# Attention and an expert layer on one core: warm-up transposes, another order of work on every engine, five weight buffers, joined diagonal steps

## The chip, the core and the metric

One NeuronCore of a Trainium2 chip runs the whole kernel. The metric is device microseconds of one execution, the median of a few. TensorE (PE) does matmuls and transposes, VectorE (DVE), ScalarE (ACT) and GpSimd (POOL) work beside it, SyncE (SP) issues most transfers; each takes its instructions strictly in the order written.

## What is computed

All operands are float32. x is 2 x 1024 rows of 256.

```
xn  = layernorm(x)
q,k,v = xn @ Wq[h]+bq, xn @ Wk[h]+bk, xn @ Wv[h]+bv      # 16 heads of 16
y   = softmax(causal(q k^T / 4)) v ;  attn = y @ Wo + bo
top2 of xn @ Wr over 8 experts, weights = softmax of the two logits
h   = (clip(silu(xn @ Wg[e]), +-7) * (xn @ Wu[e])) @ Wd[e]   # 256 wide
out = x + attn + sum over the two experts of weight * h
```

## The kernel before

**Attention.** It runs in 8 units (2 batches, 4 groups of 4 heads). A unit's q and k lie as bf16 parts packed in 96 rows (`packq`, `packk`), which SP loads from `qk_parts` in DRAM (L655) after the projections (L1125) were split by ACT, DVE and POOL (L810, L911, L816, L738) and stored (L642). First come 48 "naturals" (L1194), score products whose row maxima DVE takes from PSUM (L939 with the causal mask and a read of the accumulator, L942 without). The negated maxima go through a PE transpose (L1200), a DVE copy (L966) and an SP transfer (L665, `neg_rows`) into three more rows of `packq`. Only then can the unit's "scores" run (L1213), whose exponentials ACT takes (L838) into a ring of four `probs` buffers. A step is one block of 128 keys against a half of 512 queries, 12 steps a unit; in the four diagonal steps of a half only 512, 384, 256 and 128 queries count, and POOL zeroes the upper triangle (`mask`, L776). Then PE weighs v (`weigh_v`, L1232, 8 instructions a step), and after a half ACT copies (L848), PE transposes (L1240) and DVE normalises (L977). After a batch's last unit come the output projections of its tiles (L1249, L1258). Unit 0 sends its maxima in two parts, so its first half can start early.

**Experts.** Routing runs on DVE (L1004 to L1083) with two short PE stages. Its lists give 39 tiles of 128 rows; each has a gather of rows (L752), a fetch of its weights (L762, into `WSLOTS` buffers), two PE transposes (`x`, L1265), 16 PE instructions for gate and up (L1272, in two halves `gu1` and `gu2`), tanh on ACT, `hidden` on DVE, 4 for down (L1293), a copy on ACT (L872) and a scatter (L768). After the last scatter SP loads both expert rows per token (L675), DVE adds them (L987, L989) and SP stores the output (L683).

**Order.** `make_plan` simulates all stages with planned durations and due times and lists them per engine; the program walks these lists. `PACE` gives the stretches of attention and experts, `nat_due` spreads the naturals of the next unit over the present one, and at most 3 PSUM banks of 8 hold naturals.

Of the kernel before, what the change touches and what calls it, by code (L numbers as in the profile page):

```python
# [25 lines left out]
BF16 = mybir.dt.bfloat16  # L26
I32 = mybir.dt.int32
U32 = mybir.dt.uint32
ALU = mybir.AluOpType
# [3 lines left out]
P = 128  # L33
B, T, D = 2, 1024, 256
H, HD = 16, 16
E, F = 8, 256
# [24 lines left out]
STEPS = [(c, j) for c in range(T // BANK) for j in range((c + 1) * BANK // P)]  # L61
# [10 lines left out]
LATE = NT - 4  # L72
WROW = DC * (2 * F + D)
WSLOTS = 3
# [4 lines left out]
def step_span(n):  # L79

    c, j = STEPS[n]
    t0 = max(P * j, BANK * c)
    return t0, BANK * (c + 1) - t0


def diagonal(n):
    c, j = STEPS[n]
    return P * j >= BANK * c


def last_of_half(n):
    c, j = STEPS[n]
    return j == (c + 1) * BANK // P - 1
# [142 lines left out]
STAY = 8000  # L236
RATE = 280
SMALL = 65536
PACE = dict(attention=(40000, 415000), experts=(85000, 375000))


def make_plan():
# [8 lines left out]
    weight = [step_span(n)[1] + 100 for n in range(NS)]  # L251
# [4 lines left out]
    def nat_due(u, m):  # L256
        if u == 0:
            return 5000 if m < EARLY else 30000 + 400 * (m - EARLY)
        begin, end = due_at[NS * (u - 1)], due_at[NS * u]
        return begin + (end - begin) * 0.9 * sum(nat_weight[:m]) / sum(nat_weight)  # L260
# [5 lines left out]
    for q in range(4):  # L266
# [4 lines left out]
        job("ACT", ("ln", q), 420, [("DVE", ("ln", q))], due=2000 + q, lag=2000, size=524288)  # L271
# [4 lines left out]
    for k in range(QKS):  # L276
        b, grp, op, n = qk_tile(k)
        w = k // 2
        due = 10 * n + 6 + op if k < 4 else 15000 + 1500 * (k - 4)
# [22 lines left out]
    dve(("top",), 1200, [("ACT", ("v", NT - 1))], 20000)  # L302
    dve(("topi",), 2300, [("DVE", ("top",))], 20001)
    job("ACT", ("gates",), 216, [("DVE", ("topi",))], 20001)
    dve(("hot",), 1000, [("DVE", ("topi",))], 20002)
    pe(("route",), 1400, [("DVE", ("hot",))], 100, takes=("route",), mode="b")
    dve(("place",), 3700, [("PE", ("route",))], 20003, frees=("route",))
    for k in range(2):
        dve(("rows", k), 2300, [("DVE", ("place",))], 20004)
        dve(("tiles", k), 2950, [("DVE", ("place",))], 20004)  # L310
    pe(("list",), 2600, [("DVE", ("rows", 1)), ("DVE", ("tiles", 1))], 100, takes=("list",), mode="b")
    dve(("experts",), 1600, [("DVE", ("tiles", 1))], 20005)
    dve(("list",), 1300, [("PE", ("list",))], 20006, frees=("list",))
# [4 lines left out]
    for t in range(NT):  # L318
        job("POOL", ("residual", t), 700, [("DVE", ("bias",)), ("DVE", ("ln", 3))], 110000 + 8000 * t)

    for u in range(UNITS):
        b, g = divmod(u, G)
        for c in range(2):
# [3 lines left out]
            due = 8 + 10 * c if u == 0 else 20000 + c if u == 1 else nat_due(u, 0) - 30000 + c  # L327
            for r in range(len(RUNS)):
                job("SP", ("load", u, c, r), 900, after, due, lag=2500, size=131072)
# [7 lines left out]
    for x, (u, c0, c1) in enumerate(NEGS):  # L337
# [5 lines left out]
        job("SP", ("neg", x), 550 if c1 - c0 == 2 else 1600, [("DVE", ("neg", x))], 0, lag=2200, size=8192)  # L343

    for g in range(NS * UNITS):
        u, n = divmod(g, NS)
        c, j = STEPS[n]
        due, width = due_at[g], step_span(n)[1]
# [9 lines left out]
        if diagonal(n):  # L358
# [3 lines left out]
           ("y", u, c) if j == 0 else None, "c")  # L362
        if last_of_half(n):
            due = due_at[g + 1]
            before = (u, 0) if c else (u - 1, 1)
            after = [("PE", ("pv", g))] + ([("PE", ("y_t", *before))] if g > HALF else [])
# [7 lines left out]
            dve(("norm", u, c), 626, after, due, ("y_t", u, c))  # L374
            if u % G == G - 1:
                for t in range(TB * (u // G) + HALF * c, TB * (u // G) + HALF * (c + 1)):
                    pdue = due + 4000 * (t % HALF) if t < LATE else due
                    pe(("proj_t", t), 220, [("DVE", ("norm", u, c))], pdue, ("proj_t", t))
                    after = [("PE", ("proj_t", t)), ("PE", ("proj", t - 2)) if t >= 2 else ("PE", ("bias",))]
                    job("ACT", ("yt", t), 252, after, pdue, frees=("proj_t", t))  # L380
                    pe(("proj", t), 853, [("ACT", ("yt", t))], pdue, ("proj", t))
# [3 lines left out]
    for i in range(MAX_TILES):  # L385
# [4 lines left out]
        job("POOL", ("gather", i), 1000, after, due - 8000, lag=2000)  # L390
# [958 lines left out]
```

## Time and profile before

| | |
|---|---|
| runs | 492.13, 497.35, 497.98 us; median 497.35 |
| profiled execution | 491.57 us, its span 489.7 us |
| mean granted TensorE clock | 0.948 of 2.4 GHz |
| busy in the span | PE 89%, DVE 66%, ACT 50%, POOL 41% |
| first PE instruction | 12.78 us |

The span runs from the first to the last instruction of the profile. The launch around it is the 1.87 us between the two times. A busy PE is not PE at its peak, since the ends of matmuls are modelled.

### The profile page before, as it was taken

How to read it: one execution, taken by the hardware profiler on the slowest of the kernel's cores; microseconds unless marked ns; L12 is line 12 of the kernel's file. 1: busy time of each engine (PE TensorE's matmuls, PEld its weight loads, DVE VectorE, ACT ScalarE, POOL GpSimd, SP SyncE). 2: the span in 40 equal slices, each digit the busy share in tenths (PEclk: the TensorE clock that was granted, in tenths of full speed). 3: DMA queues.
4: the chain of work that ended last, by engine and by line, in shares of the span. 5: the costliest groups of instructions: out<-in, count | busy, mean ns of one | idle time of the engine just before them, and what ended most of it. 6: DMA issues, size and time to landing. Idle time of an engine off the chain costs nothing.

```text
span 489.7 us, 8376 instructions
## 1 busy us (share of the span) xinstructions
PE 436.2 (89%) x2791; PEld 257.6 (53%) x2791; DVE 321.9 (66%) x1007; ACT 245.4 (50%) x607; POOL 200.0 (41%) x239
## 2 busy tenths in 40 slices
PE   0996984977998998999899998999799999999996
PEld 0673631463234655666557476665556665666434
DVE  4914899769786686566744765557555676675492
ACT  0571552231555564565445642566355556565871
POOL 4410289652026055543533454335524256433210
PEclk9997986888899999999979999899979999999998
DMA  8489851481019147743963349324574354350581
GB/s 269 134 232 160 167 133 64 144 286 45 1 30 253 77 149 190 186 131 136 224 152 98 140 128 245 116 98 161 138 177 150 106 174 154 98 161 4 176 298 44
DMA packets 40374, 71.35 MB, mean 146 GB/s; under 512 B 5893, under 2 KB 30598, under 8 KB 40332
## 3 DMA queue, kind: packets, MB, share of 16 engines
q0 software_dynamic: 9360, 39.99, 25.4%
q1 hardware_dynamic: 27996, 27.54, 23.8%
q10 hardware_dynamic: 2976, 3.29, 2.1%
q8 instruction: 23, 0.38, 0.3%
q14 instruction: 19, 0.16, 0.1%
HBM read 55.85 MB, written 15.60 MB: 146 GB/s over the span
## 4 chain that ended last, share of the span: by engine, by line
PE 64%; DMA 11%; DVE 6%; POOL 6%; ACT 5%; issue 4%; SPq 2%; POOLq 0%; ACTq 0%
PE psum L1272 12%; PE psum L1232 12%; PE psum L1213 12%; PE psum L1194 11%; DMA packq<-negt 7%; PE psum L1293 6%; ACT probs L838 4%; PE psum L1258 3%; DVE psum L939 2%; PE psum L1125 2%; SPq L655 2%; POOL x L744 2%; DMA x<-in_x 2%; POOL probs L776 2%; DMA packk<-qk_parts 1%
## 5 line engine op out<-in xcount | busy, mean ns | idle before, releaser
L838 ACT ACTIVATE probs<-psum 128x512 f32<-128x512 f32 (+3 forms) x384 | 159.3, 510 | 71.4 <-PE psum L1213 70.5
L939 DVE CUSTOM_DVE_ANT_0 psum<-psum,maskrow 128x128 f32<-128x128 f32 (+3 forms) x256 | 122.1, 504 | 44.3 <-PE psum L1194 43.6
L1213 PE MATMUL psum<-packq,packk 99*128 99x512 bf16 (+3 forms) x384 | 100.2, 343 | 13.5 <-DMA packq<-negt 10.9
L1194 PE MATMUL psum<-packk,packq 96*128 96x512 bf16 (+3 forms) x384 | 99.9, 342 | 8.3 <-DMA packk<-qk_parts 5.3
L942 DVE TENSOR_REDUCE mxa<-psum 128x1 f32<-128x512 f32 x128 | 87.8, 686 | 20.3 <-PE psum L1194 20.1
L1232 PE MATMUL psum<-probs,v 128*32 128x512 f32 (+3 forms) x768 | 78.5, 502 | 8.5 <-POOL probs L776 8.0
L1272 PE MATMUL psum<-xgt,wexp 128*128 128x128 f32 x624 | 85.0, 284 | 0.0
L1272 PEld LDWEIGHTS psum<-xgt,wexp 128*128 128x128 f32 x624 | 80.8, 198 | 8.0 <-issue 5.3
L776 POOL TENSOR_SCALAR_AFFINE_SELECT probs<-probs 128x512 f32<-128x512 f32 x64 | 43.9, 689 | 93.9 <-ACT probs L838 93.5
L762 POOL DMA_INDIRECT wexp<-in_wexp,wrow x39 | 37.4, 958 | 92.5 <-PE psum L1293 87.5
L1213 PEld LDWEIGHTS psum<-packq,packk 99*128 99x128 bf16 x384 | 35.1, 100 | 69.0 <-issue 17.7
L1194 PEld LDWEIGHTS psum<-packk,packq 96*128 96x128 bf16 x384 | 36.6, 101 | 51.0 <-issue 13.4
L752 POOL DMA_INDIRECT xg<-xn_rows,token x39 | 37.7, 966 | 27.4 <-PE psum L1265 20.5
L768 POOL DMA_INDIRECT expert_rows<-yo,slots x39 | 39.8, 1021 | 17.0 <-issue 10.8
L1293 PE MATMUL psum<-wexp,hid 128*128 128x256 f32 x156 | 43.4, 403 | 0.2 <-DVE mxa L939 0.2
L1097 DVE SCALAR_TENSOR_TENSOR tanh<-tanh,psum 128x256 f32<-128x256 f32 x39 | 16.3, 418 | 35.6 <-ACT tanh L866 35.4
L872 ACT ACTIVATE yo<-psum 128x256 f32<-128x256 f32 x39 | 15.1, 387 | 43.8 <-PE psum L1293 43.7
L1293 PEld LDWEIGHTS psum<-wexp,hid 128*128 128x128 f32 x156 | 27.2, 193 | 18.3 <-issue 10.3
L1232 PEld LDWEIGHTS psum<-probs,v 128*32 128x32 f32 x768 | 18.0, 109 | 35.4 <-issue 26.7
L1125 PE MATMUL psum<-xnt,wqk 128*128 128x512 f32 x64 | 34.6, 656 | 1.0 <-DVE prod L1037 1.0
L738 POOL TENSOR_TENSOR stage<-resid,stage 128x512 bf16<-128x512 f32 x16 | 19.8, 1243 | 37.0 <-ACT stage L816 36.9
L866 ACT ACTIVATE tanh<-psum 128x256 f32<-128x256 f32 x39 | 15.1, 387 | 31.6 <-PE psum L1272 31.4
(114 smaller groups left out, 388.9 us busy)
## 6 DMA issues: line engine op xcount, KB each, us to landing
qk_parts<-stage SPq DMA_DIRECT2D x24, 256.0 KB, 3.0
stage<-expert_rows SPq DMA_DIRECT2D x16, 256.0 KB, 4.2
packq<-qk_parts SPq DMA_DIRECT2D x16, 192.0 KB, 6.7
packk<-qk_parts SPq DMA_DIRECT2D x16, 192.0 KB, 6.2
x<-in_x SPq DMA_DIRECT2D x4, 512.0 KB, 9.2
xn_rows<-probs ACTq DMA_DIRECT2D x4, 512.0 KB, 3.3
packq<-qk_parts SPq DMA_DIRECT2D x16, 128.0 KB, 6.7
packk<-qk_parts SPq DMA_DIRECT2D x16, 128.0 KB, 6.9
```

The costliest lines, as they stand in the source:

```text
L752: pool.indirect_dma_start(out=xg[:, i % 2, :], out_offset=None, in_=xn_d, in_offset=bass.IndirectOffsetOnAxis(ap=token[:, i:i + 1], axis=0))\
L768: pool.indirect_dma_start(out=z_d, out_offset=bass.IndirectOffsetOnAxis(ap=slots[:, i:i + 1], axis=0), in_=yo[:, i % 2, :], in_offset=None ...
L776: pool.affine_select(out=cols, in_=cols, compare_op=ALU.is_ge, fill=0.0, base=0, pattern=[[0, UH], [1, P]], channel_multiplier=-1).then_in ...
L838: act.activation(probs[:, g % RING, h, 0:width], psum[:, bank, 0:width], ACT.Exp, scale=SCALE)\
L939: ins = dve.tensor_tensor_reduce(out=chunk, in0=chunk, in1=maskrow[:, BANK - width:], scale=1.0, scalar=NEG, op0=ALU.add, op1=ALU.max, acc ...
L942: ins = dve.tensor_reduce(into, chunk, op=ALU.max, axis=AX.X)
L1125: return pe.matmul(psum[:, bank, :], wqk[:, op, c, P * grp:P * (grp + 1)], xnt_moe[:, c, cols], start=c == 0, stop=c == DC - 1)
L1194: pe.matmul(psum[:, bank, 0:width], packq[0:MAXROW, u % SLOTS, i // HALF, h, P * (i % HALF):P * (i % HALF + 1)], packk[0:MAXROW, u % SLOTS ...
L1213: pe.matmul(psum[:, bank, 0:width], packk[0:KROWS, u % SLOTS, j // HALF, h, P * (j % HALF):P * (j % HALF + 1)], packq[0:KROWS, u % SLOTS, ...
L1232: ins = pe.matmul(psum[32 * h:32 * h + 32, bank, t0 - BANK * c:BANK], v[:, TB * b + j, at:at + 32], probs[:, g % RING, h, 0:width], start= ...
L1272: ins = pe.matmul(psum[:, bank, P * m:P * (m + 1)], wexp[:, i % WSLOTS, at:at + P], xgt[:, i % 2, c, :], start=c == 0, stop=c == DC - 1)
L1293: ins = pe.matmul(psum[:, bank, 0:D], hid[:, i % 2, P * c:P * (c + 1)], wexp[:, i % WSLOTS, at:at + D], start=c == 0, stop=c == DC - 1)
```

## The change

- PE starts with 60 transposes of the identity into an unused bank (`warm_clock`).
- `nat_due` spreads naturals over 0.6 of a unit instead of 0.9, and the planner counts 8000 ns instead of 2200 for the transfer of the maxima, so the last natural of a unit stands further ahead of its scores.
- The stores of normalised rows (ACT) and of all but the first q and k tiles come later; the first projections after the fourth stand behind the first naturals.
- The chain that makes the list of slots, and so all experts, is due 40 us later. The additions of the bias to x on POOL (L744 before) follow the scatter of the same number.
- Five weight buffers, two of them in the space of the transposed rows, which the projections no longer read by then. `gu1` and `gu2` are one stage.
- The last two diagonal steps of a half (256 and 128 queries) are one: one activation of 384 columns, one mask of two blocks, 10 steps a unit.
- For the second batch the first half of the heads is projected after unit 5 (`half_t`, `half`, a DVE addition) and the second half at the end.

```diff
-STEPS = [(c, j) for c in range(T // BANK) for j in range((c + 1) * BANK // P)]
+STEPS = [(c, js) for c in range(T // BANK)
+         for js in [*((j,) for j in range((c + 1) * BANK // P - 2)), ((c + 1) * BANK // P - 2, (c + 1) * BANK // P - 1)]]
-LATE = NT - 4
+LATE = NT - TB
-WSLOTS = 3
+WSLOTS = 5
+OWN_WSLOTS = 3
+NEG_LAG = 8000
+SPREAD = 0.6
+WARM = 60
-PACE = dict(attention=(40000, 415000), experts=(85000, 375000))
+PACE = dict(attention=(60000, 435000), experts=(120000, 375000))
-        job("ACT", ("ln", q), 420, [("DVE", ("ln", q))], due=2000 + q, lag=2000, size=524288)
+        job("ACT", ("ln", q), 420, [("DVE", ("ln", q)), ("SP", ("load", 0, 0, 0))], due=34000 + q, lag=2000, size=524288)
...
+            def warm_clock():
+                pe.wait_ge(consts, 1)
+                for _ in range(WARM):
+                    pe.transpose(psum[:, BANKS - 1, 0:P], ident[:, :], ident[:, :])
...
+                for j, t0, width, at in step_blocks(n):
+                    ins = pe.matmul(psum[:, bank, at:at + width],
+                                    packk[0:KROWS, u % SLOTS, j // HALF, h, P * (j % HALF):P * (j % HALF + 1)],
+                                    packq[0:KROWS, u % SLOTS, c, h, t0:t0 + width], start=True, stop=True)
+                ins.then_inc(full, 1)
...
+            def transpose_first_heads(t):
+
+                if t % HALF == 0:
+                    wait_freed(pe, ("y_t", G + G // 2 - 1, t // HALF % 2))
+                bank, full = wait_room(pe, ("half_t", t))
+                pe.transpose(psum[:, bank, 0:P], y[:, t % TB, 0:P], ident[:, :]).then_inc(full, 1)
+
+            def project_first_heads(t):
+                wait_freed(pe, ("half_t", t))
+                bank, full = wait_room(pe, ("half", t))
+                pe.matmul(psum[:, bank, 0:D], yt_half[:, t % 2, :], wo[:, 0, :], start=True, stop=True).then_inc(full, 1)
```

**Place 1, PE, from the transpose of unit 3's negated maxima to its first scores.** Before, with naturals of the next unit as L1194, scores as L1213:

```order
L1200 MATMUL psum<-identb,negm 96x128
L1194 MATMUL psum<-packk,packq 128x512
L1194 MATMUL psum<-packk,packq 128x128
L1194 MATMUL psum<-packk,packq 128x256
L1232 MATMUL psum<-probs,v 32x128 x4
L1265 MATMUL psum<-ident,xg 128x128 x4
L1194 MATMUL psum<-packk,packq 128x384
L1194 MATMUL psum<-packk,packq 128x512
L1194 MATMUL psum<-packk,packq 128x128
L1240 MATMUL psum<-ident,yraw 128x128 x4
L1272 MATMUL psum<-xgt,wexp 128x128 x12
L1213 MATMUL psum<-packq,packk 128x512 x4
```

In the changed program (maxima transposed in L1252, naturals L1246, scores L1265, weighing of v L1285, experts L1332 to L1351), from the same transpose on:

```order
L1252 MATMUL psum<-identb,negm 96x128
L1265 MATMUL psum<-packq,packk 128x384 x4
L1332 MATMUL psum<-ident,xg 128x128 x4
L1285 MATMUL psum<-probs,v 32x512 x4
L1351 MATMUL psum<-wexp,hid 128x256 x2
L1342 MATMUL psum<-xgt,wexp 128x128 x16
L1351 MATMUL psum<-wexp,hid 128x256 x2
L1285 MATMUL psum<-probs,v 32x384 x4
L1265 MATMUL psum<-packq,packk 128x256
L1265 MATMUL psum<-packq,packk 128x128
L1265 MATMUL psum<-packq,packk 128x256
L1265 MATMUL psum<-packq,packk 128x128
```

Before, unit 3's first scores (L1213, 512 wide) are the last row. In the changed program the scores shown are still unit 2's last ones; unit 3's first (L1265, 128x512) comes at the seventh row after these.

**Place 2, POOL, the masks of unit 0's first half (L776) and the additions to x (L744).** Before:

```order
L738 TENSOR_TENSOR stage<-resid,stage 128x512 x8
L744 TENSOR_TENSOR x<-x,bo 128x256
L738 TENSOR_TENSOR stage<-resid,stage 128x512
L744 TENSOR_TENSOR x<-x,bo 128x256 x5
L776 AFFINE_SELECT probs<-probs 128x4x128
L744 TENSOR_TENSOR x<-x,bo 128x256
L738 TENSOR_TENSOR stage<-resid,stage 128x512
L744 TENSOR_TENSOR x<-x,bo 128x256 x3
L776 AFFINE_SELECT probs<-probs 128x4x128
L744 TENSOR_TENSOR x<-x,bo 128x256
L776 AFFINE_SELECT probs<-probs 128x4x128
L744 TENSOR_TENSOR x<-x,bo 128x256 x2
L776 AFFINE_SELECT probs<-probs 128x4x128
L744 TENSOR_TENSOR x<-x,bo 128x256 x3
```

In the changed program, with masks as L814 and q and k parts as L767:

```order
L767 TENSOR_TENSOR stage<-resid,stage 128x512 x8
L814 AFFINE_SELECT probs<-probs 128x4x128
L767 TENSOR_TENSOR stage<-resid,stage 128x512 x3
L814 AFFINE_SELECT probs<-probs 128x4x128
L767 TENSOR_TENSOR stage<-resid,stage 128x512 x3
L814 AFFINE_SELECT probs<-probs 128x8x128
L767 TENSOR_TENSOR stage<-resid,stage 128x512 x2
L793 DMA wexp<-in_wexp,wrow 128x1536 x2
L781 DMA xg<-xn_rows,token 128x256 x2
L814 AFFINE_SELECT probs<-probs 128x4x128
```

All 16 additions have left this place; the third mask covers two blocks (128x8x128).

**Place 3, DVE, after the second part of unit 0's maxima is negated and the routing begins (MAX_INDEX).** In the changed program, with the five parts of the negation, then the routing:

```order
L996 TENSOR_TENSOR mxa<-mxa,mxb 128x16
L1001 TENSOR_SCALAR negm<-mxa 128x16
L1002 SCALAR_TENSOR_TENSOR negr<-mxa,negm 128x16
L1003 CAST negm<-negr 128x16
L1004 TENSOR_TENSOR negm<-negr,negm 128x16
L984 ISA psum,mxa<-psum,maskrow 128x128
L984 ISA mxa 128x1
L1057 MAX_INDEX topi<-top,lg 128x8 x16
L1058 TENSOR_TENSOR dl<-top 128x16
L1011 COPY negt<-psum 96x128
L956 SCALAR_TENSOR_TENSOR resid<-psum,bqk,stage 128x512
```

Before, the routing's rows stood after the first part of the maxima (`negm` of 16 columns, then the copy), with unit 0's other 32 naturals still to come:

```order
L959 TENSOR_TENSOR negm<-negr,negm 128x16
L966 COPY negt<-psum 96x128
L911 SCALAR_TENSOR_TENSOR resid<-psum,bqk,stage 128x512
L1004 MAX top<-lg 128x8 x16
L1010 MAX_INDEX topi<-top,lg 128x8 x16
L1011 TENSOR_TENSOR dl<-top 128x16
L911 SCALAR_TENSOR_TENSOR resid<-psum,bqk,stage 128x512
L1015 CAST topf<-topi 128x32
```

The second part of unit 0's maxima, on which its last 8 steps wait, has moved from behind the routing to ahead of it.

## Rows read from the trace of the kernel before

**Rows 1.** The page, busy time, then PE and its granted clock in 40 slices.
```profile
PE 436.2 (89%) x2791; PEld 257.6 (53%) x2791; DVE 321.9 (66%) x1007; ACT 245.4 (50%) x607; POOL 200.0 (41%) x239
...
PE   0996984977998998999899998999799999999996
...
PEclk9997986888899999999979999899979999999998
```
**Rows 2.** The page, the chain that ended last, by engine.
```profile
PE 64%; DMA 11%; DVE 6%; POOL 6%; ACT 5%; issue 4%; SPq 2%; POOLq 0%; ACTq 0%
```
**Rows 3.** Windows: stretch, length, busy per engine (instructions), granted clock, DMA share, GB/s.
```profile
35.79:50.00 14.21, 8.90 (x30) 5.21 (x30) 6.77 (x28) 2.60 (x8) 1.15 (x1) 0.76 1.15 162
50.00:65.00 15.00, 15.00 (x80) 8.81 (x79) 12.56 (x76) 7.60 (x19) 6.29 (x7) 1.00 0.72 171
65.00:90.00 25.00, 16.15 (x94) 6.27 (x92) 21.55 (x32) 9.29 (x21) 19.88 (x20) 0.73 0.29 69
90.00:151.40 61.40, 53.09 (x271) 25.04 (x269) 52.07 (x169) 23.64 (x51) 22.05 (x24) 0.92 0.39 115
151.40:487.20 335.80, 320.04 (x2231) 195.76 (x2231) 210.21 (x646) 187.68 (x473) 137.22 (x159) 0.97 0.51 148
188.00:196.00 8.00, 6.30 (x53) 4.03 (x53) 5.43 (x23) 3.51 (x10) 3.57 (x4) 1.00 0.94 237
239.00:250.00 11.00, 8.24 (x50) 6.52 (x51) 4.92 (x20) 3.97 (x9) 4.02 (x5) 0.78 1.04 220
299.00:309.00 10.00, 8.11 (x45) 5.66 (x44) 5.70 (x22) 4.79 (x12) 3.63 (x5) 0.89 0.90 225
350.00:361.00 11.00, 7.68 (x41) 5.62 (x40) 3.06 (x12) 4.18 (x9) 3.98 (x5) 0.70 1.03 268
```
**Rows 4.** Timeline of PE at the start: start, length, instructions.
```profile
12.78 3.65 PE L1118 MATMUL psum<-ident,probs 128*128 128x128 f32 x16 [12.78 <-DVE probs L902]
16.21 3.78 PE L1125 MATMUL psum<-xnt,wqk 128*128 128x512 f32 x8
24.15 1.91 PE L1118 MATMUL psum<-ident,probs 128*128 128x128 f32 x16
```
**Rows 5.** Pieces of the chain: start, length, what.
```profile
33.80 7.26 DMA packk<-qk_parts
64.03 2.96 POOL x L744 x5
107.03 0.47 DVE psum L939
107.56 0.61 DVE mxa L942
146.37 5.05 DMA packq<-negt
159.29 0.86 PE psum L1213 x4
296.27 8.98 DMA packq<-negt
327.57 1.79 PE psum L1272 x16
331.50 0.87 PE psum L1293 x4
334.61 1.06 PE psum L1293 x4
```
**Rows 6.** Groups by line: shapes, count, busy, mean ns, idle before.
```profile
L1265 PE MATMUL psum<-ident,xg 128*128 128x128 f32 x78 | 15.1, 280 | 3.4 <-DMA xg<-xn_rows,token 3.2
L776 POOL TENSOR_SCALAR_AFFINE_SELECT probs<-probs 128x512 f32<-128x512 f32 x64 | 43.9, 689 | 93.9 <-ACT probs L838 93.5
L1100 DVE SCALAR_TENSOR_TENSOR hid<-tanh,psum 128x256 f32<-128x256 f32 x39 | 16.4, 421 | 1.3
L911 DVE SCALAR_TENSOR_TENSOR resid<-psum,bqk,stage 128x512 f32<-128x512 f32 x16 | 11.8, 747 | 15.0 <-ACT stage L810 14.9
```

## The prediction before the run

> **What bounds the kernel now.** I read the page first, then the chain that ended last, then windows cut where the chain changes. PE is busy for 89% of the span; the slices show it short of work mainly in the first third and in single slices later, with a lower clock in or next to them [rows 1]. The chain is 64% PE, and 11% is transfers [rows 2]. So the time is PE's work, plus PE's idle time, plus what the lower clock costs. The windows give the last two: a granted clock of 0.73 in a stretch of 25 us costs 0.27 x 25 = 6.8 us against full speed [rows 3].
>
> From 35.79 to 151.4 PE is idle for 5.3 + 0 + 8.9 + 8.3 = 22.5 us and loses 3.4 + 0 + 6.8 + 4.9 = 15.1 us to the clock. In the same 115.6 us DVE is busy for 6.8 + 12.6 + 21.6 + 52.1 = 93.0 us [rows 3]. This stretch belongs to DVE: the maxima of units 0 and 1, routing, and the residual parts of q and k. PE has few scores to do while DVE routes, since the second part of unit 0's maxima stands behind the routing (place 3). Around 65 the chain runs over POOL's additions to x, 2.96 us for five of the 16 [rows 5], which stand ahead of the masks (place 2).
>
> From 151.4, where unit 1's scores start, to PE's end at 487.2, PE has 335.8 - 320.0 = 15.8 us idle and 0.03 x 335.8 = 10.1 us from the clock [rows 3]. More than half lies where scores wait for the transfer of the maxima, which takes from 5.05 (at 146.37) to 8.98 us (at 296.27) from issue to landing [rows 5], while PE has little left to do (place 1). Four windows around such waits lose, idle and clock, 1.7 + 0 (188), 2.8 + 2.4 (239), 1.9 + 1.1 (299) and 3.3 + 3.3 (350), together 16.5 us [rows 3]. The other 9.4 us are spread, most of them at the end, where last scores, mask, copies and projection follow one another.
>
> **The head, to 41 us.** The first 16 transposes take 3.65 us, 0.228 each; 16 at 24.15 take 1.91 us, 0.119 each, and the matmuls right behind the first ones (8 in 3.78 us at 16.21) hold that faster pace already [rows 4]. I read that as the lower level first, raised by nothing but transposes, though the page grants full clock there [rows 1]. The warm-up starts when the identity is ready, near 2 us by my estimate from the short first constants on POOL; with 16 slow and 44 fast transposes it takes 3.65 + 44 x 0.119 = 8.9 us and is over before 12.78. Then the real ones save 3.65 - 1.91 = 1.7 us. All 60 at the slow pace would take 13.7 us, end near 15.7 and hold the real ones back by 2.9.
> The Trainium skill ("TensorE: Matmul & The Clock Gate", Part 4, PE-mode transpose) says that transposes do not engage the full clock, which would be this last case; the rows speak against it.
> The stores of normalised rows leave ACT's queue ahead of the q and k parts, and their 2 MB leave the time when unit 0 is loaded; the last piece of that load landed 7.26 us after its issue at 33.80 [rows 5]. In all I put the first natural 1.8 us earlier, from 41.1 to 39.3; the bounds are 2.9 later (the long warm-up) and the idle 5.3 us earlier. What PE idles there is filled with v, which was in the list anyway.
>
> **From 39.3 to unit 1's first scores.** The changed order puts 13 more naturals (unit 2's tenth to 22nd), three gate-and-up stages and two down stages ahead of this point. A natural costs DVE 0.47 us plus a short read (384 wide, masked) or 0.61 (512 wide) [rows 5]; scaled by width, the 13 come to 5.9 us. A hidden stage is two of 0.421 [rows 6], three are 2.5. Of the 93.0 us above, one residual part of 0.75 [rows 6] stood before 41.1. So DVE has 92.2 + 8.4 = 100.6 us to do. Before, it did 92.2 in the 110.3 us from 41.1, and waited 18.1. What made it wait (no scores for PE during routing, a cold PE, additions ahead of masks) mostly goes, but q and k projections still stand between naturals. I take half, 9 us, with 2 and 18 as bounds. Unit 1's scores then start at 39.3 + 100.6 + 9 = 148.9. PE can follow: its busy 93.1 us there, less the clock's 15.1, plus 9.1 (next line), are 87.1.
> For that, PE has more behind it: 13 naturals, 4736 columns at 0.86 us for 2048, 2.0 us; three tiles' gate and up at 1.79, 5.4; two down at 0.87, 1.7 [rows 5]. Together 9.1 us.
>
> **The rest.** PE's work after 151.4 was 335.8 - 15.8 - 10.1 = 309.9 us; less 9.1 is 300.8. Whole gate-and-up stages and joined steps leave 25 fewer changes between kinds of PE work (171 for 196, counted in the two orders). A down stage takes 1.06 us behind another kind and 0.87 within its own [rows 5], so a change costs up to 0.19; I take 0.1, 2.5 us. That leaves 298.3.
> Waits for the maxima: 16.5 become 2. Between the transpose and the scores that need it PE now has, at place 1, four scores, some weighings of v and five expert stages, about 10 us, and 10 to 15 in the other units. The slowest transfer is 8.98, plus about 1 for copy and issue. If the cover fails, all 16.5 stay.
> The other 9.4 stay. The projection by heads takes 8 transposes and 16 matmul instructions from the end, but PE must do them elsewhere, and the joined last step has a mask of double size ahead of it; I take nothing, within 2 us.
> New waits: naturals are denser, and gathers share POOL with masks. Nothing in the trace prices this. The bounds are none and, in six units, the 2.4 us that the four windows idle on average, 15; I take 4, as DVE's work per unit (some 23 us of maxima plus hidden stages) still fits in the 40 us of PE's work beside it.
> The masks, 64 of 0.689 us, become 48, 16 of them of double size; POOL is idle for 93.9 us before them [rows 6], which hides it; uncovered it would be at most some 0.6 us in each of 16 halves. Fetches can start two tiles earlier; PE hardly waited for one, so nothing.
>
> **The sum.** 148.9 + 298.3 + 2 + 9.4 + 4 + 2.5 (PE's last instruction to the end) = 465.1 us of span against 489.7, 24.6 less. The profiled execution was 491.57 and would be 467.0. It lies a little below the lowest run (492.13); 5.0% off the median of 497.35 gives 472.5. My account of DVE's waits is cautious, so I put 471.
>
> **The rivals.**
> (a) The start gives nothing: DVE still waits its 18 us because PE's list is in the way and ACT, with exponentials and parts of q and k at once, is late. For it: all engines take work in fixed order, and PE and DVE are both nearly full there. The sum loses 9: 481. Chance 0.15.
> (b) The start goes with 2 us of waits, and no new ones come later: 11 us better, 460. Chance 0.08.
> (c) The transfers of the maxima are still waited for, since they are served along with fetches, of which two more can now be out: 14.5 us stay, 486. Against it: the slowest transfer of the trace fits in the cover. Chance 0.08.
> (d) The warm-up does not raise the clock: 2.9 us lost and 1.7 not gained at the head, 476. The pace of the matmuls at 16.21 speaks against it. Chance 0.04. This is the case of the Trainium skill's sentence above.
> (e) Slower than before. The experts start later and end at the same due time, so tiles come in close pairs. A gather is issued only when the tile two before is transposed, behind scatters, fetches and masks on POOL. So far PE's matmuls waited 3.2 us for gathers in 39 tiles [rows 6]. If each of 39 came 0.95 us late, that is 37 us: 508, and from there on it is slower by over 2%. By the order some 8 us of PE's work lie between a gather's release and its use, so I give 0.05.
>
> **How the numbers follow.** The likeliest case has 0.60; its own range is 462 to 480, from DVE's waits and the new waits, which will hardly all go one way. The whole range, 456 to 487, takes in (a) to (d) and leaves out (e) and strays. A measurement of this kernel can tell about 2% from no change, 487.4 on the fast side. Faster: likeliest 0.58, (b) 0.08, (d) 0.04, of (a) 0.11, of (c) 0.02, together 0.83. Within 2%: 0.11, the rest of these. Slower: 0.06, with (e) and a little of (c).
>
> **What would show it.** First transposes at 0.12 us each, the first natural near 39; unit 1's first scores near 149 with DVE over 85% busy from 40 on; after 150 no wait for the transfer of the maxima above 1 us and no granted clock under 0.9; PE idle after that for about 11 us, not 15.8. More idle time there with DVE or a gather as its releaser would mean that the density was too much; a first natural after 42, that the warm-up was in the way.

## The result, and the profile after

| | before | changed |
|---|---|---|
| median | 496.33 us (10 runs, 490.51 to 499.51) | 447.56 us (10 runs, 443.97 to 450.76) |
| profiled execution | 491.57 us, span 489.7 | 449.52 us, span 447.8 |
| mean granted TensorE clock | 0.948 | 0.985 |

The ratio is 0.9043, with a 95% interval of 0.8995 to 0.9091. It leaves out executions that are over 1.5% slower than the fastest of their kernel, so it differs a little from the quotient of the medians, here and in the table of the experiments. The forecast was 471, with a range down to 456: the sign was right, the gain about twice the forecast one.

Busy times, PE's slices and the granted clock, the rows that answer to [rows 1], and the chain, which answers to [rows 2]:

```profile
PE 423.1 (94%) x2851; PEld 256.0 (57%) x2851; DVE 317.7 (71%) x1015; ACT 237.6 (53%) x551; POOL 194.0 (43%) x223
...
PE   7899897789799999999999998999999999999996
...
PEclk9899799999989999999999999999999999999999
...
PE 64%; DVE 10%; DMA 8%; POOL 6%; ACT 6%; issue 6%; POOLq 0%; SPq 0%; DVEq 0%; ACTq 0%
```

PE is at 9 from the twelfth slice on but for the 25th and the last, the clock at 9 from the thirteenth on. Summed over windows of 10 us, PE idled 53.5 us and lost 25.6 to the clock before; in the changed kernel it idles 24.7 and loses 6.8. Together that is 47.6 us less, against a span that is 41.9 shorter. The difference of 5.7 us is the warm-up (8.7 us of transposes that compute nothing) less 3.0 us of other work of PE; where those 3.0 were saved is not shown.

Windows of the changed kernel, which answer to [rows 3] (stretch, length, busy per engine, granted clock, DMA share, GB/s). Unit 1's first scores are at 140.5, PE's last instruction ends near 445.3:

```profile
38.03:65.00 26.97, 24.78 (x83) 10.71 (x82) 25.52 (x98) 8.10 (x18) 4.32 (x4) 0.87 0.61 182
65.00:90.00 25.00, 19.75 (x109) 7.80 (x111) 23.92 (x83) 14.88 (x28) 11.38 (x11) 1.00 0.71 168
90.00:140.50 50.50, 45.26 (x340) 29.06 (x330) 46.29 (x145) 19.72 (x44) 26.92 (x28) 0.97 0.73 213
140.50:200.00 59.50, 59.01 (x419) 29.43 (x417) 43.72 (x141) 39.31 (x88) 26.91 (x32) 1.00 0.45 125
200.00:300.00 100.00, 97.40 (x711) 64.69 (x704) 61.90 (x199) 52.77 (x126) 52.94 (x59) 1.00 0.59 170
300.00:404.00 104.00, 103.66 (x752) 68.57 (x750) 75.17 (x242) 56.45 (x135) 47.71 (x51) 1.00 0.47 140
404.00:447.80 43.80, 39.09 (x293) 17.83 (x290) 22.65 (x51) 30.33 (x72) 10.40 (x12) 1.00 0.45 146
...
38.03:140.50 102.47, 89.79 (x523) 47.57 (x522) 95.74 (x324) 42.70 (x89) 42.62 (x41) 0.95 0.69 194
140.50:445.30 304.80, 299.16 (x2163) 180.52 (x2161) 203.12 (x632) 178.86 (x419) 137.96 (x153) 1.00 0.50 147
```

The first three rows still belong to DVE (95.74 of 102.47 us, 93%). From 140.5 on PE waits for almost nothing: 304.80 - 299.16 = 5.6 us in 300, at full clock. Of these, 2.6 lie between 200 and 300, and most of that is one gather, the longest piece of DMA in the chain after 140.5 (before it, a gather of 10.22 us at 111.40 stands there):

```profile
266.71 1.13 POOL probs L814
...
268.00 9.20 DMA xg<-xn_rows,token
...
277.25 0.44 PE psum L1332 x2
```

The start of PE, which answers to [rows 4] (start, length, instructions, idle before):

```profile
2.00 8.73 PE L1162 MATMUL psum<-ident 128*128 128x128 f32 x60 [2.00 <-POOLq L756]
12.65 3.42 PE L1170 MATMUL psum<-ident,probs 128*128 128x128 f32 x16 [1.92 <-DVE probs L947]
15.87 3.82 PE L1177 MATMUL psum<-xnt,wqk 128*128 128x512 f32 x8
...
38.03 0.77 PE L1246 MATMUL psum<-packk,packq 96*128 96x128 bf16 x5
```

The warm-up takes 8.7 us, 8.9 were forecast. But in this execution the real transposes still took 3.42 us, hardly less than the 3.65 of [rows 4].

After 404 (the last natural ends at 400.6 and unit 7's maxima leave at 404.5) the longest share of the chain is ACT's exponentials. Three pieces of it:

```profile
414.39 2.29 ACT probs L876 x6
...
416.99 1.44 ACT probs L876 x3
...
434.94 0.31 ACT probs L876
```

### The profile page after: what moved, and what is told of

Its sections match the earlier page's. It is cut to its first block, busy times and chain, and to the rows that moved or that the text cites. A ratio compares the mean times of both kernels' runs of the same rounds, so it can differ in the third digit from the quotient of the medians.

```text
span 447.8 us, 8423 instructions
## 1 busy us (share of the span) xinstructions
PE 423.1 (94%) x2851; PEld 256.0 (57%) x2851; DVE 317.7 (71%) x1015; ACT 237.6 (53%) x551; POOL 194.0 (43%) x223
## 4 chain that ended last, share of the span: by engine, by line
PE 64%; DVE 10%; DMA 8%; POOL 6%; ACT 6%; issue 6%; POOLq 0%; SPq 0%; DVEq 0%; ACTq 0%
PE psum L1285 12%; PE psum L1342 12%; PE psum L1246 11%; PE psum L1265 9%; PE psum L1351 6%; DMA xg<-xn_rows,token 5%; ACT probs L876 5%; PE psum L1201 3%; DVE psum L984 3%; PE psum L1325 2%; PE psum L1177 2%; POOL probs L814 2%; DMA x<-in_x 2%; PE psum L1332 2%; PE psum L1294 1%
## 5 line engine op out<-in xcount | busy, mean ns | idle before, releaser
L876 ACT ACTIVATE probs<-psum 128x512 f32<-128x512 f32 (+1 forms) x320 | 151.7, 580 | 33.7 <-PE psum L1265 33.2
L987 DVE TENSOR_REDUCE mxa<-psum 128x1 f32<-128x512 f32 x128 | 87.8, 686 | 16.0 <-PE psum L1246 15.8
L1246 PE MATMUL psum<-packk,packq 96*128 96x512 bf16 (+3 forms) x384 | 95.5, 332 | 1.8 <-DVE mxa L987 0.5
L1265 PE MATMUL psum<-packq,packk 99*128 99x512 bf16 (+3 forms) x384 | 90.4, 327 | 2.7 <-DVE resid L956 1.5
L1285 PE MATMUL psum<-probs,v 128*32 128x512 f32 (+3 forms) x768 | 74.4, 493 | 3.0 <-POOL probs L814 2.7
L1246 PEld LDWEIGHTS psum<-packk,packq 96*128 96x128 bf16 x384 | 35.1, 98 | 51.3 <-issue 16.7
L1265 PEld LDWEIGHTS psum<-packq,packk 99*128 99x128 bf16 x384 | 32.9, 97 | 45.7 <-issue 14.0
L814 POOL TENSOR_SCALAR_AFFINE_SELECT probs<-probs 128x512 f32<-128x512 f32 (+1 forms) x48 | 38.5, 803 | 46.9 <-ACT probs L876 46.7
L799 POOL DMA_INDIRECT expert_rows<-yo,slots x39 | 39.3, 1009 | 28.2 <-ACT yo L917 17.3
L1342 PE MATMUL psum<-xgt,wexp 128*128 128x128 f32 x384 | 48.2, 281 | 0.3
L1342 PEld LDWEIGHTS psum<-xgt,wexp 128*128 128x128 f32 x384 | 46.9, 197 | 2.6 <-issue 1.8
L793 POOL DMA_INDIRECT wexp<-in_wexp,wrow x24 | 23.1, 964 | 56.0 <-PE psum L1351 46.1
L1144 DVE SCALAR_TENSOR_TENSOR tanh<-tanh,psum 128x256 f32<-128x256 f32 x39 | 16.3, 419 | 38.9 <-ACT tanh L911 38.5
L767 POOL TENSOR_TENSOR stage<-resid,stage 128x512 bf16<-128x512 f32 x16 | 20.9, 1314 | 49.0 <-ACT stage L854 48.9
L1285 PEld LDWEIGHTS psum<-probs,v 128*32 128x32 f32 x768 | 19.4, 108 | 33.1 <-issue 26.7
L1342 PE MATMUL psum<-xgt,xnt 128*128 128x128 f32 x240 | 29.4, 276 | 0.0
L1342 PEld LDWEIGHTS psum<-xgt,xnt 128*128 128x128 f32 x240 | 28.3, 192 | 2.0 <-issue 1.6
```

What stands on the lines that cost most here:

```text
L799: pool.indirect_dma_start(out=z_d, out_offset=bass.IndirectOffsetOnAxis(ap=slots[:, i:i + 1], axis=0), in_=yo[:, i % 2, :], in_offset=None ...
L814: pool.affine_select(out=cols, in_=cols, compare_op=ALU.is_ge, fill=0.0, base=0, pattern=pattern, channel_multiplier=-1).then_inc(probs_ma ...
L876: act.activation(probs[:, g % RING, h, 0:width], psum[:, bank, 0:width], ACT.Exp, scale=SCALE)\
L987: ins = dve.tensor_reduce(into, chunk, op=ALU.max, axis=AX.X)
L1246: pe.matmul(psum[:, bank, 0:width], packq[0:MAXROW, u % SLOTS, i // HALF, h, P * (i % HALF):P * (i % HALF + 1)], packk[0:MAXROW, u % SLOTS ...
L1265: ins = pe.matmul(psum[:, bank, at:at + width], packk[0:KROWS, u % SLOTS, j // HALF, h, P * (j % HALF):P * (j % HALF + 1)], packq[0:KROWS, ...
```

## The experiments

Each kernel is the changed one with one part undone, unless it is said otherwise. The changed kernel was run again beside three of them (early stores, early list, no warm-up), with 448.33 us, ratio 0.9092 [0.9044, 0.9140]; these stand against 448.33, the others against 447.56. The four kernels marked * ran beside faster runs of the kernel before (486.20 to 492.21), so their ratios are high by about 1%; the last column goes by the medians.

| kernel | median us | ratio to before | against the changed one |
|---|---|---|---|
| naturals over 0.9, lag 2200 | 474.41 | 0.9638 [0.9563, 0.9712] | +26.9 |
| naturals over 0.9 only | 475.06 | 0.9599 [0.9537, 0.9662] | +27.5 |
| lag 2200 only | 448.53 | 0.9081 [0.9035, 0.9127] | +1.0 |
| old due times * | 458.74 | 0.9364 [0.9232, 0.9495] | +11.2 |
| diagonal steps apart * | 454.67 | 0.9285 [0.9192, 0.9379] | +7.1 |
| early stores | 453.15 | 0.9190 [0.9148, 0.9232] | +4.8 |
| last projection whole * | 453.00 | 0.9243 [0.9130, 0.9356] | +5.4 |
| no warm-up | 452.33 | 0.9169 [0.9120, 0.9218] | +4.0 |
| early list of slots | 449.61 | 0.9121 [0.9079, 0.9164] | +1.3 |
| three weight buffers * | 448.46 | 0.9173 [0.9045, 0.9300] | +0.9 |
| gate and up in two stages | 447.38 | 0.9058 [0.8993, 0.9123] | -0.2 |
| 76 warm-up transposes | 448.39 | 0.9114 [0.9028, 0.9199] | +0.8 |
| 76, experts due to 395 us | 450.50 | 0.9121 [0.9048, 0.9194] | +2.9 |
| naturals over 0.45 | 446.62 | 0.9026 [0.8956, 0.9096] | -0.9 |
| before, 0.6 and lag 8000 | 481.26 | 0.9777 [0.9702, 0.9852] | |
| before, these and new due times | 487.43 | 0.9833 [0.9762, 0.9904] | |

The ten runs of the changed kernel in the result lie between 443.97 and 450.76 us. Against that spread, differences of 3 us and less are not told apart from none.

Not every part was undone. The change also has other planned durations and lags for gathers, fetches and scatters (1000 ns each before, now 1250, 1300 and 1300; the lag of a fetch 5000 ns instead of 2000), unit 7's naturals due 10 us earlier, and unit 1's load due at 60 us instead of 20. What these are worth, no run shows.

### The planner's numbers for the maxima

Both undone in the changed kernel:

```diff
-NEG_LAG = 8000
-SPREAD = 0.6
+NEG_LAG = 2200
+SPREAD = 0.9
```

> The changed kernel with the planner's old numbers for the maxima: transfer counted at 2200 ns, naturals spread over 0.9 of a unit. Theory (the waits for the transfer of the maxima, 16.5 us before, went because of these two numbers): the waits of PE for it come back, 10 to 17 us in idle time and clock, median 457 to 465. Rival (they went because other parts of the change gave each unit other work to hide them, or the gain is elsewhere): under 5 us slower, below 453.

It took 474.41 us, 26.9 more where 10 to 17 were expected, and the waits for the transfer were back. Waits of PE in it (what, us in total, times, longest), then two pieces of its chain:

```profile
PE psum L1265 <- DMA packq<-negt: 16.1, 5, 7.9
```

```profile
219.15 6.42 DMA packq<-negt
...
280.75 10.05 DMA packq<-negt
```

The same two numbers alone in the kernel before (`* 0.9` to `* 0.6`, `lag=2200` to `lag=8000`):

> The kernel before with only these two numbers changed (spread 0.6, transfer counted at 8000 ns). Theory: 10 to 17 us faster than before (481 to 487 against 496), no wait of scores for the transfer above 1 us after 150 us; start up to 150 us as before. Rival (denser naturals cost as much in new waits): within 5 us of before.

It took 481.26 us, by the ratio 11 us less than before, as expected. Its windows before and after unit 1's first scores (PE's last instruction ends at 476.7):

```profile
41.10:153.70 112.60, 95.38 (x468) 46.69 (x466) 91.44 (x298) 41.19 (x95) 47.23 (x48) 0.81 0.44 109
153.70:476.70 323.00, 312.31 (x2233) 191.09 (x2231) 206.90 (x649) 185.82 (x473) 138.65 (x160) 1.00 0.54 156
```

After the first scores PE loses 10.7 us, where it lost 15.8 + 10.1 = 25.9 before [rows 3]: 15.2 us less, nearly the 16.5 that I had read from the four windows. The start gives 2.3 back (153.7 for 151.4). So here the waits for the maxima went, the other 9.4 us stayed, and hardly any new ones came.

Then each number alone in the changed kernel.

> The changed kernel with the planned transfer of the maxima at 2200 ns again, naturals still spread over 0.6 of a unit. With both numbers undone it took 26 us longer than the changed one, and scores waited for packq<-negt again. Theory A: the planned lag is what keeps the transfer covered, so most comes back: 462 to 474 us, and PE's L1265 shows waits for that transfer of over 10 us in sum. Theory B: the denser naturals finish a unit's maxima early whatever the lag, so the transfer is covered by position: 447 to 454 us and under 3 us of such waits.

> The changed kernel with naturals spread over 0.9 of a unit again, the planned transfer still 8000 ns. Theory A (the lag covers the transfer): 448 to 456 us, with no wait of over 3 us in sum for packq<-negt, since the planner puts other work between. Theory B (the density does it): 462 to 474 us with waits of scores for packq<-negt or for the last maxima of DVE.

The lag does nothing at this density: 448.53 us, and PE waits for `packq<-negt` once, for 0.8 us. The spread is the whole effect: 475.06, a little beyond theory B's range, and neither the maxima nor DVE is what PE waits for. Waits of PE with 0.9 and a planned lag of 8000:

```profile
PE psum L1332 <- DMA xg<-xn_rows,token: 17.3, 5, 5.9
PE psum L1285 <- POOL probs L814: 4.4, 5, 1.3
```

Not one of the longer waits is for the maxima any more, and yet the time is that of the kernel where most were. Four windows of this kernel, each around a unit's last maxima and the next first scores:

```profile
165.00:185.00 20.00, 16.66 (x123) 12.52 (x122) 13.43 (x49) 5.26 (x14) 9.70 (x10) 0.91 0.83 193
225.00:245.00 20.00, 17.73 (x115) 9.11 (x112) 11.43 (x40) 10.70 (x24) 10.48 (x13) 0.83 0.87 212
280.00:295.00 15.00, 9.05 (x57) 8.36 (x56) 3.56 (x13) 2.51 (x8) 3.92 (x5) 0.77 0.90 199
335.00:355.00 20.00, 15.63 (x119) 13.20 (x119) 10.35 (x38) 4.97 (x14) 9.89 (x12) 0.91 0.89 221
```

They idle 3.3 + 2.3 + 6.0 + 4.4 = 16.0 us and lose 1.8 + 3.4 + 3.5 + 1.8 = 10.5 to the clock, 26.5 us together. The changed kernel loses 2.9 us in four such windows (165 to 185, 205 to 225, 262 to 282, 316 to 336), so 23.6 of the 27.5 us lie there. The timeline of the third shows how:

```profile
277.79 0.98 POOL L781 DMA_INDIRECT xg<-xn_rows,token  x1 [0.30 <-issue]
...
283.53 0.98 POOL L781 DMA_INDIRECT xg<-xn_rows,token  x1 [0.30 <-issue]
287.45 0.29 PEld L1332 LDWEIGHTS psum<-ident,xg 128*128 128x128 f32 x2 [6.39 <-DMA xg<-xn_rows,token]
```

The gather of 277.79 landed 9.6 us later. SP's instructions show what else is under way there. First this kernel around unit 4's maxima, then the changed one:

```profile
273.94 0.30 SPq L684 DMA_DIRECT2D packq<-qk_parts  x1
...
277.90 0.73 SPq L694 DMA_DIRECT2D packq<-negt  x1
```

```profile
258.37 0.73 SPq L694 DMA_DIRECT2D packq<-negt  x1
264.78 0.31 SPq L684 DMA_DIRECT2D packq<-qk_parts  x1
```

The load of a later unit's q and k (L684, 12 transfers in some 7 us) waits for the last scores of the present unit and follows them at once. With late naturals unit 3's scores end at 273.9, the load starts, and only then do unit 4's maxima leave (277.9); its first scores come at 296.4, after 22.5 us without any scores, in which PE has expert tiles, weighings of v and naturals. In the changed kernel the maxima leave at 258.4, ahead of the last scores of unit 3 (264.8) and of the load, and unit 4's scores start at 270.6. That the load is what makes the transfers slow is likely, but was not tested apart. What a longer planned lag changes is the filler. In the planner's durations, 3.0 to 5.8 us of PE's work stand between a unit's last maxima and its first scores with a lag of 2200 (units 2 to 7), and PE waits for the transfer; 8.7 to 11.0 with 8000 (units 2 to 6), most of it expert tiles, and PE waits for a gather. The wait changed its name, not its place or its size.

Denser still:

> The changed kernel with naturals spread over 0.45 of a unit instead of 0.6. Going from 0.9 to 0.6 was worth 27 us, since the last unit's scores start 30 us earlier (416 instead of 446 us). Theory A: 0.6 already covers everything, so the start of the last unit's scores moves little and DVE's maxima, denser still, hold PE up here and there: 446 to 454 us. Theory B: more is to be had, the last scores start before 412 us: 438 to 445 us.

446.62 us, not told apart from 0.6. The last unit's scores start at 414.4 for 416.5, and after the first natural no wait of PE for DVE is longer than 1.5 us. So 0.6 has used up what there is, and denser naturals cost nothing that can be told apart.

The numbers alone, in the kernel before, with `PACE` too:

> The kernel before with the planner's numbers alone: naturals over 0.6, a planned transfer of 8000 ns, and the due times of attention and experts of the changed kernel; no code of a stage is changed. Before with the two numbers for the maxima alone took 481. Theory A: the due times add what they are worth in the changed kernel, 10 us: 468 to 473 us. Theory B: they pay only together with the later list of slots and the joined steps, which they were set for: 479 to 484 us.

Neither theory holds: 487.43 us. By the medians that is 6 us worse than without the new due times, by the ratios, whose intervals overlap, 3; they bring nothing here, and are worth 11 in the changed kernel:

> The changed kernel with the old due stretches, attention 40 to 415 us and experts 85 to 375 us. Theory (due times only choose between ready stages; PE always has one): within 3 us of the changed kernel. Rival (attention ahead of experts leaves more steps with no filler): 5 us or more off.

458.74 us. With the old due times unit 1's scores start earlier (136.0), but PE idles and loses 43.6 us in all, for 31.5 and 29.4 in the two profiles of the changed kernel. The worth of due times depends on the rest of the plan.

### The start

```diff
-WARM = 60
+WARM = 0
```

> Without the 60 warm-up transposes once more, since the first look put it 5 us above the changed kernel, on another chip. Theory 1 (the clock had fallen again before the real transposes, only 0.6 us of the head was gained): within 1.5 us of the changed kernel. Rival (the warm-up is worth more than its head shows, by the order of arrivals of later transfers): 4 to 6 us slower.

452.33 against 448.33 us, run side by side: the warm-up is worth 4.0. An earlier run without it took 453.20, beside the next kernel with its 448.39. With 76 of them:

> 76 warm-up transposes instead of 60, so that PE is busy until about 12.6 us. Theory 1 (only the pause of 1.9 us before the real transposes lost the clock): 16 real transposes in about 1.9 us instead of 3.42, granted clock 1.00 from 13 to 16 us, first qk matmul near 14.7. Whether that moves the first natural (38.03) is open: if PE's chain sets it, 1.5 us earlier and the kernel 1.5 us faster; rival: DVE's last normalised rows and the stores set it, and nothing moves.

448.39 us, no gain over 60. But this run shows what the profiled one hid. Windows of it at the start, during the warm-up and over the real transposes, then the same of the changed kernel:

```profile
2.00:6.00 4.00, 3.99 (x19) 4.00 (x20) 0.00 (x0) 1.28 (x1) 3.25 (x14) 1.00 0.94 307
6.00:10.70 4.70, 4.70 (x45) 4.70 (x44) 2.95 (x13) 0.00 (x0) 1.05 (x1) 1.00 1.06 338
12.65:16.00 3.35, 2.54 (x18) 2.10 (x19) 3.24 (x13) 1.86 (x4) 0.39 (x1) 1.00 0.07 14
```

```profile
12.65:16.00 3.35, 3.35 (x17) 3.30 (x18) 3.28 (x14) 1.76 (x3) 0.02 (x1) 0.54 0.03 5
```

In the first 4 us a transpose takes 0.21 us, then 4.70/45 = 0.104: PE came from 1.2 to 2.4 GHz with nothing but transposes. (The granted clock reads 1.00 in both rows; the halved time of one transpose is what shows the two levels.) It kept the upper level over its pause of 0.69 us here, and lost it (0.54) in the changed kernel's profiled execution, where the pause was 1.92 us. In the second profile of the changed kernel it was kept over 1.70:

```profile
12.68 1.06 PE L1170 MATMUL psum<-ident,probs 128*128 128x128 f32 x8 [1.70 <-DVE probs L947]
14.04 1.09 PE L1170 MATMUL psum<-ident,probs 128*128 128x128 f32 x8 [0.30 <-DVE probs L947]
```

There 16 real transposes take 2.15 us of PE, and the first natural comes at 36.9 for 38.0. The two profiles without a warm-up have it at 38.6 and 40.2.

The stores at their old due times (`due=2000 + q`, `15000 + 1500 * (k - 4)`, and no wait of the stores for unit 0's load):

> The changed kernel with the stores of normalised rows and the later q and k projections at their old due times. Theory (the first load of q and k is what they disturb): first natural at 40 to 41.5 instead of 38.0, PE idle before it up to 4 us, median 449 to 453. Rival (later stores gain through the whole first third, since DVE gets residual parts later): 5 us or more slower.

453.15 us, 4.8 more. The first natural moved by less than 1 us (38.9), so most of this is lost later:

```profile
38.80:137.80 99.00, 81.57 (x461) 40.47 (x462) 89.93 (x318) 38.67 (x82) 30.89 (x29) 0.90 0.65 154
```

Unit 1's scores start no later (138.0), but up to there PE idles 17.4 us and loses 9.9 to the clock, for 12.7 and 5.1 in the changed kernel, and has 8 us more work left behind it. Its longest wait is 4.2 us for the routing on DVE. Why the stores do that is open.

The list of slots at its old due time, with the additions to x free of the scatters:

```diff
-    dve(("top",), 1200, [("ACT", ("v", NT - 1))], 60000)
+    dve(("top",), 1200, [("ACT", ("v", NT - 1))], 20000)
...
-        job("POOL", ("residual", t), 700, [("DVE", ("bias",)), ("DVE", ("ln", 3)), ("POOL", ("scatter", t))], 110000 + 8000 * t)
+        job("POOL", ("residual", t), 700, [("DVE", ("bias",)), ("DVE", ("ln", 3))], 110000 + 8000 * t)
```

> The changed kernel with the list of slots due at 20 us as before and the additions to x not tied to scatters. Theory (half of the start's gain comes from maxima ahead of routing and masks free of additions): unit 1's first scores come 5 to 10 us later than 140.5 with DVE waits as before, median 453 to 460. Rival (the list's place does not matter, DVE has the same work in any order and experts can then fill PE earlier): within 2 us of the changed kernel.

449.61 us, 1.3 more, not told apart from none. The second part of unit 0's maxima is sent late again (unit 0's second half starts at 106.0, for 86.4), and yet unit 1's scores start no later (138.0), with 4 us more of PE's work left behind them (303.2 for 299.2). So places 2 and 3, on which I had put the gain of the start, are worth little of it.

### Steps, projection, stages, buffers

Diagonal steps apart (`for js in [(j,) for j in range((c + 1) * BANK // P)]`):

> The changed kernel with the last two diagonal steps of a half apart again, 12 steps a unit. Theory (ACT saves 4 activations' fixed part in 16 halves, PE some changes of kind, both small beside PE's work, but ACT sets the pace after the naturals end at 404 us): 1 to 5 us slower. Rival: nothing, or faster, since the joined mask of 1.1 us is in front of the last weighing.

454.67 us, 7.1 more. Unit 1's scores start at 144.0, 3.5 us later; PE's idle and clock losses in all are 35.8 us, for 31.5 and 29.4 in the two profiles of the changed kernel. After unit 1's first scores:

```profile
143.80:451.40 307.60, 302.99 (x2167) 181.95 (x2166) 204.65 (x629) 183.68 (x476) 144.35 (x170) 1.00 0.52 150
```

PE idles 4.6 us there, 1.0 less than in the changed kernel, but is busy for 303.0 us, 3.8 more. So what the joined steps save lies ahead of 144 and in PE's work, not in waits of the rest. ACT is busy with exponentials 157.4 us in 384 instructions, for 151.7 in 320 (the group of L876).

The last projection whole (all chunks after the last unit, no `half` stages):

> The changed kernel without the projection by heads: tiles 8 to 15 are projected whole at the end. Theory of the prediction (PE does the same work elsewhere, gain nothing within 2 us): 446 to 450. Rival (at the end PE waits anyhow for ACT's exponentials, and the end after the last weighing is bare): 8 transposes and 8 matmuls after the last half come back bare, 2.5 to 5 us slower.

453.00 us. From the start of the last scores to the end it takes 15.3 us for 11.2. Windows from unit 7's first scores to PE's last instruction, for this kernel, the changed one and the one before:

```profile
410.80:450.20 39.40, 33.84 (x228) 17.77 (x228) 20.47 (x45) 24.84 (x57) 7.55 (x9) 0.91 0.48 154
```

```profile
416.50:445.20 28.70, 27.04 (x206) 11.42 (x203) 20.34 (x46) 22.64 (x54) 6.63 (x8) 1.00 0.63 205
```

```profile
451.30:487.20 35.90, 31.90 (x208) 16.89 (x208) 20.23 (x46) 23.41 (x60) 6.65 (x9) 0.95 0.51 169
```

Idle time and clock together cost 5.6 + 3.5 = 9.1 us with the whole projection, 1.7 in the changed kernel and 4.0 + 1.8 = 5.8 before.

Gate and up in two stages again, and three weight buffers:

> The changed kernel with gate and up in two stages again, everything else as it is. My prediction gave a change between kinds of PE work 0.1 us: 39 tiles cut in two allow up to 39 more changes, so 0 to 4 us longer, 448 to 452 us, with PE busy up by that much. Rival: shorter stages fit better between scores and the time falls by 1 to 3 us. Second rival: parts interact, as the undone joined steps and the undone projection by heads did, which cost 5 to 6 us each: 452 to 455 us.

> The changed kernel with three weight buffers instead of five. Theory (PE hardly waited for a fetch before, so two more buffers hide nothing): within 2 us of the changed kernel (448). Rival (denser tiles need them): PE waits for fetches, 4 us or more slower.

447.38 and 448.46 us: neither part is worth anything that can be told apart from none. Counted in the planned orders, splitting gate and up gives only 12 more changes between kinds of PE work, 10 of them after unit 1's first scores, where PE is busy for 301.3 us instead of 299.2.

### Beyond the changed kernel

> The changed kernel with 76 warm-up transposes and the experts' due times ending at 395 instead of 375 us. After the naturals end, near 404 us, the chain of the changed kernel is ScalarE's exponentials, and PE has little else there. Theory A: experts that are due later fill PE at the end and leave scores, and so exponentials, earlier: 440 to 446 us. Theory B: the experts' tanh and copies then stand between the exponentials on ScalarE, and the last scatters and loads of expert rows come late: 450 to 458 us.

The edit is `WARM = 76` and `experts=(120000, 395000)`. 450.50 us, 2.1 above the kernel with 76 transposes alone and so theory B if any: PE idles 6.3 us after 440, where additions of expert rows and their loads now stand in the chain. None of the kernels is told apart from the changed one on the fast side.

## Why the prediction was wrong

The sum was 465.1 us of span, and the trace has 447.8: 17.3 of the 23.4 us. The other 6.1 lie in the scale: the changed kernel's profiled execution lies 2.0 above its median, not below like the one of before, while the sum had been raised by 4.0 us, from 467.0 to 471, since the profiled execution of before lay under its median. The sum's arithmetic stands but for rival (a), whose 9 us on top of 471 give 480 and not 481.

**The waits of the rest** are the failed step, 9.8 of the 17.3 us: I had 2 for the maxima, "the other 9.4 stay" and 4 of new ones, 15.4; the windows have 5.6. The waits for the transfer of the maxima went, as forecast, and the four new ones did not come: naturals over 0.45 are denser still and cost nothing. Of the 9.4 at most 5.6 stayed. I had kept them because I costed the projection by heads at nothing. Undone, it costs 5.4 us, and its windows lie where I had put most of the 9.4: from unit 7's first scores on, PE loses 5.8 us before, 1.7 in the changed kernel and 9.1 without this part. In the kernel before with the two numbers alone, which lacks it, the rest loses 10.7 us, about the 9.4 and little else. The joined steps, costed at nothing too, are worth some 7 us, but not in these waits. (The shortest transfer of the maxima in the chain of before took 2.92 us, not 5.05 as I wrote; only the longest, 8.98, was used.)

**From the first natural to unit 1's scores**, 7.1 us too many. The start at 38.0 for 39.3 adds 1.3 to that. DVE's work was 95.7 us and not 100.6, and it waited 6.7, not 9. By the counts of its groups it did 11 more naturals than before, not 13, and two more hidden stages, not three, which is some 1.7 of the 4.9 us. The reasons I gave for the shorter waits are hardly borne out: the early list of slots with the additions free costs 1.3 us, not told apart from none. Only the diagonal steps apart lengthen the stretch clearly, to 107 us. What else shortens the stretch, from 110.3 to 102.5 us with more work in it, is open: with the other parts undone one at a time it stayed at 97 to 105 us.

**PE's work in the rest** was forecast at 298.3 us and measured at 299.2. Whether 0.1 us a change between kinds of work is right is not shown: splitting gate and up again made 12 changes and not up to 39, too few to tell.

**The head.** The warm-up's length (8.9, measured 8.7), the raised clock and the saving on the transposes stand, though the saving appears only in those executions that keep the clock over the pause (16 transposes in 2.15 us of PE, for 3.42 where it was lost). Rival (d), the Trainium skill's sentence ("TensorE: Matmul & The Clock Gate", Part 4, PE-mode transpose) that transposes do not engage the full clock, does not agree with the runs here: 0.21 us a transpose became 0.104. In time the warm-up is worth 4.0 us, more than the 1.7 that I had for it.

**Rivals.** (a) and (c) did not come: DVE's waits fell, and no transfer of the maxima was waited for. (b), at 460, was the nearest and not far enough, since it kept the 9.4 us. (e), gathers that come too late, hardly happened in the changed kernel: PE waits for them three times, 5.0 us in all for 3.2 before. It is real: in the kernel with naturals over 0.9 and a lag of 8000 PE waits 17.3 us for gathers. The condition was the spread, not the later start of the experts.

**Where the parts go.** The parts undone one at a time cost 27.5 + 11.2 + 7.1 + 5.4 + 4.8 + 4.0 + 1.3 = 61.3 us, for a total gain of 48.8. The two numbers alone in the kernel before give 11 us by the ratio, with the due times 8. I had priced the waits at what the trace of before showed. That held for the kernel before (15.2 us of losses after the first scores), but in the changed one late naturals cost 27: from unit 1's first scores on PE idles 22.9 us and loses 9.9 to the clock with naturals over 0.9, against 5.6 in all. The gap is a longer one there. Between the last scores of units 3 and 4 and the first of the next unit lie 22.5 and 20.0 us, where before it was 13.7 and 6.1 (and 16.8 and 13.4 in the changed kernel with both numbers undone). Why it grew is open.

## What to carry to other kernels

Where a transfer is waited for, ask what the scheduler can put in its place and whether that filler itself depends on something in flight: a longer planned latency alone moved the wait from the maxima to the gathers, while naturals that were done earlier removed it (the maxima then left ahead of the next load). Don't keep an unexplained sum of small waits as a constant: edits that shorten the bare ends of dependent chains act on it. Price a plan's numbers together, in the program in which they stand.

## What the runs showed of the hardware

- Transposes alone took PE from 1.2 to 2.4 GHz (0.21 us each in the first 4 us, 0.104 after). Whether the level outlived the pause before the real transposes differed between executions: in the 15 profiles with a warm-up, 8 keep it, over pauses of 0.34 to 2.63 us, and in 7, with pauses of 1.41 to 3.15 us, the granted clock falls to 0.5 before or during the 16 real transposes.
- A gather of 128 rows of 1 KB has a median of 3.8 us from issue to landing. Of the 39 gathers of the changed kernel 13 took over 6 us, up to 10.2; the DMA engines were busy to 0.80 and more during each, and each overlaps the issue of a load of a unit's q and k or starts within 8 us of it. The small transfer of the maxima took up to 10.05 us at such a place. That the loads are the cause was not tested apart.
